# Six graph layers on one core: ScalarE's stages of the third SAGE layer shifted by two blocks, and the bias tables placed within the layers

### Which function is being tuned?

```python
h = relu(layernorm(x))
# three SAGE layers (the first two with relu)
h = mean_over_edges(h[src] -> dst) @ Wl + bl + h @ Wr
x = x + h3
h = relu(layernorm(x))
# three graph convolutions (the first two with relu)
h = (segment_sum(h @ W [src] * norm_src) * norm_dst) + b
x = x + h3
```

### Which lines change?

In SAGE3 the stages of SyncE that load the rows and store the residual, and those of ScalarE that copy the turned rows, stage the indices and scale the product, go two blocks further ahead. The root (4) and the output (0) on ScalarE, the load of x (8) and the store of the output (0) on SyncE, and all stages of VectorE and PE stay. The bias table of each SAGE layer is placed after the store of block 191 (of 0 to 195), and no longer after the last store. The bias parts are cut before the keys are made.

```diff
                 def store(t, k, r, b, u):
                     store_rows(ph, t, k, r, b)
+                    if ph in SAGES and isinstance(b, int) and b == BLOCKS - 5:
+                        place_bias(ph)
 
                 if ph == SAGE3:
-                    stages = [(18, load), (4, keep), (8, other), (0, store)]
+                    stages = [(20, load), (6, keep), (8, other), (0, store)]
...
                 for_ring(sp, stages)
-                if ph in SAGES:
-                    place_bias(ph)
...
                 if ph == SAGE3:
-                    stages = [(4, l_deviation), (14, rows_out_t), (15, stage_idx), (7, l_prod_out), (0, l_finish)]
+                    stages = [(4, l_deviation), (16, rows_out_t), (17, stage_idx), (9, l_prod_out), (0, l_finish)]
...
             check_edges()
+            cut_bias()
             make_keys()
-            cut_bias()
```

### Where does the old version spend its time?

One profiled execution on the slowest core, in us unless ns is written; L12 is line 12 of the kernel. 1 busy time (PEld: TensorE's weight loads), 2 busy tenths in 40 slices (PEclk: granted clock), 3 DMA queues, 4 the chain that ended last, 5 costly groups with the idle time before them and its releaser, 6 DMA issues.

```text
span 4741.2 us, 130343 instructions
## 1 busy us (share of the span) xinstructions
PE 3878.4 (82%) x25907; PEld 3179.6 (67%) x25907; DVE 3914.1 (83%) x10417; ACT 3352.6 (71%) x9803; POOL 2491.9 (53%) x2380
## 2 busy tenths in 40 slices
PE   0056668999989999988888888599998999888888
PEld 0011117999979999966666666477776777766666
DVE  6999998888878888877877887677886778788888
ACT  0046768899979998967777777577776777666666
POOL 2000005666656666644444444277776777677776
PEclk9995558999999999999999998799999999999999
DMA  2047665666656666657777777678886888799998
GB/s 64 0 155 224 219 225 185 202 201 201 201 164 201 202 202 200 201 174 239 243 238 238 236 236 233 205 243 249 252 248 210 249 248 251 226 296 315 315 312 284
DMA packets 594773, 1041.47 MB, mean 220 GB/s; under 512 B 127956, under 2 KB 129684, under 8 KB 594699
## 3 DMA queue, kind: packets, MB, share of 16 engines
q1 hardware_dynamic: 518283, 883.84, 56.0%
q0 software_dynamic: 76416, 156.83, 14.0%
HBM read 628.11 MB, written 412.67 MB: 220 GB/s over the span
## 4 chain that ended last, share of the span: by engine, by line
DVE 26%; PE 21%; issue 20%; ACT 11%; DVEq 8%; DMA 7%; POOL 3%; ACTq 2%; SPq 1%; POOLq 0%
PE bank L1551 8%; DVE ring L1301 5%; DVEq L1275 4%; DVE bn L1173 4%; DMA slot_rows<-h_b,idx_four 4%; ACT part L677 3%; PE bank L1558 3%; POOL slot_rows L627 3%; DMA slot_rows<-h_a,idx_four 3%; PE bank L1567 3%; DVE onehot L1261 3%; ACT result L701 2%; DVE xt_sb L1037 2%; ACT ring L738 2%; PE bank L1583 2%
## 5 line engine op out<-in xcount | busy, mean ns | idle before, releaser
L627 POOL DMA_INDIRECT slot_rows<-h_a,idx_four x1176 | 1221.9, 1039 | 1612.4 <-issue 1124.6
L627 POOL DMA_INDIRECT slot_rows<-h_b,idx_four x1176 | 1244.6, 1058 | 589.1 <-issue 511.7
L1301 DVE TENSOR_TENSOR ring<-ring,bank 128x368 f32 x2352 | 1250.5, 532 | 294.6 <-ACT ring L738 90.8
L677 ACT ACTIVATE part<-bank,inv_deg 128x128 f32<-128x128 f32 x2352 | 675.0, 376 | 312.1 <-PE bank L1558 288.1
L1261 DVE TENSOR_SCALAR onehot<-cst,slot_place 128x368 fp32r<-128x368 f32 x2352 | 887.6, 419 | 6.9 <-issue 3.7
L1583 PE MATMUL bank<-cst,x_rows 128*128 128x128 f32 x4704 | 719.5, 277 | 85.7 <-DMA x_rows<-h_b 60.1
L1565 PE MATMUL bank<-onehot,slot_hi 128*128 128x368 f32 x1960 | 738.3, 377 | 19.3 <-issue 9.7
L738 ACT COPY ring<-bank 128x512 f32<-128x512 f32 x1176 | 719.2, 612 | 40.0 <-PE bank L1583 40.0
L1551 PEld LDWEIGHTS bank<-w_l,ring 128*128 128x128 f32 x4704 | 622.4, 196 | 127.3 <-issue 91.9
L1551 PE MATMUL bank<-w_l,ring 128*128 128x128 f32 x4704 | 644.2, 281 | 51.2 <-DVE ring L1313 30.3
L1551 PE MATMUL bank<-w_g,ring 128*128 128x128 f32 x4704 | 686.0, 289 | 0.0
(11 more groups left out here) (172 smaller groups left out, 4627.4 us busy)
## 6 DMA issues: line engine op xcount, KB each, us to landing
h_a<-result SPq DMA_DIRECT2D x588, 256.0 KB
x_rows<-h_a SPq DMA_DIRECT2D x588, 256.0 KB
h_b<-result SPq DMA_DIRECT2D x588, 256.0 KB
x_rows<-h_b SPq DMA_DIRECT2D x588, 256.0 KB
res_rows<-x SPq DMA_DIRECT2D x198, 256.0 KB
res_rows<-residual SPq DMA_DIRECT2D x196, 256.0 KB
out<-result SPq DMA_DIRECT2D x195, 256.0 KB
keys<-x SPq DMA_DIRECT2D x192, 256.0 KB, 3.9
```

What stands on the lines that cost most here:

```text
L627: pool.indirect_dma_start(slot_rows[k][:, j, :], None, H_IN[ph][:, :], bass.IndirectOffsetOnAxis(ap=idx_four[r // UN][:, k * PAIR + j:k * ...
L677: last_op = act.activation(part[k][:, at], prod[k % 2][:, at], ACT.Copy, scale=factor[:, bass.ds(b * RPP + i, 1)])
L1301: return dve.tensor_tensor(at, at, slot_banks(ph, k)[j][:, 0:WIN].rearrange("d (i p) -> d i p", i=RPP), ALU.add)
```

### What were the times without the change?

| what | value |
|---|---|
| time, median of 3 | 4744.53 us (4743.14 to 4756.89) |
| profiled execution | 4742.96 us, span 4741.2 us |
| busy: PE, VectorE, ScalarE, GpSimd | 82%, 83%, 71%, 53% |
| mean granted clock of TensorE | 0.926 |
| VectorE idle before its ring additions, 2100 to 2900 us (SAGE3) | 153.8 us |
| ScalarE idle before its scaled rows, same stretch | 153.8 us, 135.0 of them until PE's product |
| ScalarE idle before its root, same stretch | 63.1 us, until VectorE's variance |
| ScalarE, one block: two copies, scaled rows, output | 0.57 and 0.59, 1.15, 1.65 us |

### What was expected?

The prediction took VectorE to bound the third SAGE layer, about 3.65 us a step; 4744.5 us plus 145 for waits on x, less 10 for tables and early cut, gave about 4880 us, range 4795 to 4945.

### Did it help?

The kernel now needs 3.8% more time.

| | before | after |
|---|---|---|
| median | 4748.7 us (4 runs, 4743.1 to 4756.9) | 4933.5 us (4 runs, 4924.8 to 4937.7) |
| ratio to before | 1 | 1.0385 (1.0362 to 1.0409) |
| profiled execution, span | 4741.2 us | 4922.9 us |
| first load of SAGE3 issued | 2060.9 us | 2041.8 us |
| first load of the next layer issued | 3066.6 us | 3249.8 us |

The kernel is slower by 185 us. The third SAGE layer (SAGE3) is reached 19 us sooner and takes 202 us more, and the three last layers take the same.

A forecast was written before the change was run, and what follows sets the result against it.

The forecast's parts named there:

- the tables and the early cut: Bias tables moved out of the gaps between layers and bias cut sooner at the start: together a gain of about 10 us.
- the copies two blocks sooner: ScalarE's copies in the third SAGE layer: claimed to have little to give, since VectorE is the limit there.
- the pause: VectorE's long pause, one per lap of eight blocks: claimed its own, since ScalarE and PE are idle in it.
- a loop closes through output, buffer and landing: Third SAGE layer, VectorE's combine to its add two steps later: 11.6 us, or 10.9 with PE not behind; 8.3 before.
- The landing: Load of x into the freed buffer, from issue until landed: taken as 4.3 us within the loop.
- Its price: VectorE's added waits for x in the third SAGE layer: 6 us a lap, over 24 laps about 145 us.
- three pairs of steps in a lap: VectorE's steps outside the pause, claimed to pay the wait of 2.6 to 3.3 us: 6 us a lap.
- the late root: ScalarE's root behind the same later product: adds up to 2 us per four blocks, mostly inside the wait for x.
- The cut of the bias: Bias cut sooner, filling a wait at the kernel's start: a gain of some 3 us.
- Taking the 21 table issues out of the gap: SyncE's table issues ahead of the last four stores: gives back perhaps 5 us at the third boundary, 1 or 2 elsewhere.

### Why was the prediction right, and what it got too small?

**The main cause.** The change put ScalarE's scaled rows two blocks further ahead of its output. The output of a block frees the buffer into which x is loaded for VectorE's addition eight blocks later. That output now stood behind a product that PE makes two blocks later, so the load was issued later and no longer had time to land. VectorE, which sets the pace of the third SAGE layer, then waited 139 us in 800 us for loads of x, where it had waited for none, and 195 us in the whole layer, whose time grew by 202 us (1005.7 to 1208.0). With x in four buffers of its own, loaded ten blocks ahead, the waits for loads were gone and the kernel fell from 4933.5 to 4832.3 us; with the root moved two blocks ahead as well it took 4745.3 us, against 4727.6 with the tables and the early cut alone. And the kernel before, with nothing but the load of x five blocks ahead instead of eight and first in SyncE's step, took 5018.0 us.

**That the copies two blocks sooner had nothing to give: right.** VectorE was the limit there, nearly back to back but for one pause of about 7 us a lap (eight blocks). With both loops opened the shifted kernel was still 18 us slower than the one without the shift (4745.3 and 4727.6 us). ScalarE's own wait for the variance did vanish in the changed kernel, 63.1 us to 0.0, and its wait for PE's product grew from 135 to 265 us. The forecast called the pause VectorE's own because ScalarE and PE were idle in it. For ScalarE that is a misreading: in the pause from 2404.03 to 2410.76 us it worked until 2410.44, and was idle only behind it, until PE's product. The pause is VectorE's own all the same: the chain of work that ended last gives 5.9 of its 6.7 us to VectorE's sequencer at the line that loads register values (L1275).

**That a loop closes through output, buffer and landing: right, and drawn from the lists of stages.** The forecast had 10.9 to 11.6 us from a combine to the addition two steps later, where VectorE needed 8.3; two turns of the trace are 10.3 and 12.6. The landing was taken at 4.3 us; afterwards 3.5 us was the median of one group of these loads and 4.4 of the other, with single ones from 2.8 to 6.5.

**Its price: too small.** The sum had a wait of 2.6 to 3.3 us for each of three pairs of steps in a lap, put that at 6 us, and came to 145 us in all. Three such waits are 7.8 to 9.9 us, so by its own terms the price over 24 laps was 187 to 238 us. Measured are 8.4 us a lap in the mean and 202 us more for the layer. The term that was mis-sized is the 6 us a lap. That the product without the slip holds the measured value is partly luck, for the count was off too: two pairs pay, not three, and both additions of a pair wait, 1.8 to 2.9 us each. The sum let a late addition make good for the next. In the lap shown the second of each pair waited for a load that landed late (5.1 and 6.3 us from issue to addition). The first load of the second pair also stood behind products that PE made at half its clock, after an idle time of 4.3 us. So 4933.5 us stands 54 us above the forecast of 4880, within the range of 4795 to 4945.

**That the late root hides in the same wait: right.** The inverse waited 0.2 us in 800 us of the changed kernel; with x in its own buffers and the root as changed it waited 81 us, 2.25 each (the forecast had up to 2). The two loops do not add up: over the 4727.6 us of the tables and the early cut alone, the late root alone costs 105 us (4832.3), the loop through the load with the root moved along 264 us (4991.3), and both together 206 us (4933.5). That the root moved along alone would make it worse was not foreseen: ScalarE then waits for the variance again, 78 us, now in front of the output that the load needs.

**The tables and the early cut: right in sign, half in size.** Alone they took 4727.6 us against 4746.2, a ratio of 0.9962, 19 us; the forecast had 10. The cut of the bias is 13 us of small operations on VectorE, moved into its wait for the edge windows: that wait fell from 18.2 to 5.5 us, and the start of the first layer came 11.7 us sooner (736.84 to 725.10). The forecast had put this at 3 us, the largest miss here. Taking the 21 table issues out of the gap behind the third SAGE layer gave only 4 us, as forecast (5), since the last four stores stand behind them.

**Reading the gap and the issue.** The Trainium skill, page Perfetto Trace Analysis, section Optimization Strategy, says to look for gaps on the engine that should be saturated and for what will update the semaphore, and that a gap that repeats can mean too few buffers for the next tile. The trace agrees: a wait before the addition of x, 1.8 to 2.9 us long in the lap shown, comes 66 times in 800 us, and four more buffers of x, loaded ten blocks ahead, remove it. The same page of the Trainium skill, section Per-instruction lifecycle, says that of a DMA the whole movement of data lies outside the window of its instruction; here the issue was 0.34 us and the landing 2.8 to 6.5 us behind its start.

**What stays open.** The cause of two smaller shifts in the lap was not tried. The pause is shorter in the changed kernel (5.2 us in the mean, 6.9 before), which gives back about 1.7 us a lap; VectorE's waits for PE's slot sums are longer (30.6 us in 133 blocks, 10.1 in 162 before), which costs about 1.4. They nearly cancel, and that is why the waits for loads come so close to the layer's growth. Nor does a run take PE's half clock apart from the waits that brought it about. As an estimate from the rows, it cost at most the 2 us by which those products came later (4.2 us less 2.3), 48 us over 24.5 laps, part of which is inside the waits for x.

### What carries over to other kernels?

A stage moved ahead in an engine's list moves all that stay back: look for what the late ones free, and follow it through the load into that buffer to the engine that sets the pace, with the landing in the sum. Where a move stretches two loops, the trace shows the waits of the longer one alone, and the shorter appears when the longer is mended: here either remedy alone left the kernel slower than before (4832.3 and 4991.3 us), and both were needed to come back to 4745.3. Before paying for them, ask what the shift itself gains; here it was nothing. Work moved off a gap gains little if the gap's last store comes to stand behind it (4 us of 16); work moved into an existing wait gained nearly in full (13 us of cutting into an 18 us wait gave 11.7 us).

### What did the runs show of the hardware?

The 256 KB loads of x landed 2.8 to 6.5 us after their issue in 800 us of the changed kernel, with medians of 3.5 and 4.4 us in the two groups; one number for it missed the lateness of single ones. The twelve small table copies took 0.64 us each of SyncE's issue, where a 256 KB load took 0.34. Loading register values at the turn of a lap held VectorE for 4.3 to 7.5 us in single laps of the two kernels (L1275 in the chain of work that ended last). After PE had stood idle for 4.3 us its granted clock was 0.50, and a product of eight matmuls took 1.9 us instead of 1.05; after an idle time of 1.3 us at the same place it stayed at 1.00.
